# Mixture-of-experts stage with chunks of 8, 20, 24 and 12 token tiles instead of four of 16

**Profiler page.** How to read it: one execution, slowest core, us unless ns; L and a number is a source line. 1 busy time by engine, 2 the same in 40 slices (tenths; PEclk the granted TensorE clock), 3 DMA queues, 4 the chain that set the end, 5 groups by cost and what they waited for, 6 DMA issues and landing times. The chain is left out here.

```text
span 1588.9 us, 44297 instructions
## 1 busy us (share of the span) xinstructions
PE 1272.0 (80%) x16894; PEld 1022.9 (64%) x16894; DVE 970.5 (61%) x2461; ACT 839.3 (53%) x2146; POOL 696.8 (44%) x792
## 2 busy tenths in 40 slices
PE   5888988899589998879999997996229856959960
PEld 2566656666366665469889896885218855859860
DVE  2566666767488887147787787996306516535542
ACT  1455556556477887245545553565126743636640
POOL 2344344434243443027456472321340775773635
PEclk9999999999699999889899897998559987979985
DMA  3000000000100000083000001111312333534532
GB/s 43 26 25 21 26 25 26 22 26 9 56 21 22 21 21 22 0 223 86 4 3 4 3 4 33 35 39 28 99 53 68 103 100 100 151 108 137 148 92 66
DMA packets 144445, 83.40 MB, mean 52 GB/s; under 512 B 39104, under 2 KB 139008, under 8 KB 144256
## 3 DMA queue, kind: packets, MB, share of 16 engines
q1 hardware_dynamic: 127616, 59.75, 13.6%
q0 software_dynamic: 8192, 16.79, 3.7%
q10 hardware_dynamic: 8448, 4.20, 0.9%
HBM read 35.60 MB, written 40.89 MB: 48 GB/s over the span
## 5 line engine op out<-in xcount | busy, mean ns | idle before, releaser
L1168 POOL TENSOR_TENSOR pi_base<-pi_wy,pi_lin 128x320 f32<-128x320 f32 x192 | 159.4, 871 | 156.2 <-ACT pi_lin L1133 156.2
L524 POOL TENSOR_TENSOR wa_sc<-wa_sc,wa_mx 128x1024 f32<-128x1024 f32 x64 | 121.8, 1902 | 206.1 <-DVE wa_mx L339 206.1
L1817 POOL DMA_INDIRECT x_sorted<-moe_vn,moe_idx x128 | 124.7, 974 | 129.2 <-DVE moe_idx L1740 91.1
L1763 DVE SCALAR_TENSOR_TENSOR moe_act<-moe_g,moe_ws,moe_sil 128x256 f32<-128x256 f32 x184 | 80.4, 479 | 162.4 <-ACT moe_sil L1613 156.9
L1825 POOL DMA_INDIRECT moe_gb<-y_sorted,moe_idx x128 | 122.6, 958 | 104.5 <-DMA y_sorted<-moe_yo 48.5
L1558 PE MATMUL moe_y<-moe_ws,moe_act 128*128 128x128 f32 x736 | 100.9, 282 | 53.8 <-DVE moe_yo L1770 53.7
L1558 PEld LDWEIGHTS moe_y<-moe_ws,moe_act 128*128 128x128 f32 x736 | 98.2, 197 | 61.8 <-DVE moe_act L1763 56.8
L1148 DVE SCALAR_TENSOR_TENSOR pi_cub<-pi_ps,pi_wy 128x320 f32<-128x320 f32 x192 | 94.4, 492 | 64.1 <-ACT pi_lin L1133 45.4
L1132 ACT ACTIVATE pi_w<-pi_ps 128x256 f32<-128x256 f32 x192 | 87.0, 453 | 86.6 <-PE pi_ps L1073 86.6
L1607 ACT ACTIVATE moe_xT<-moe_tr 128x256 f32<-128x256 f32 x92 | 35.3, 384 | 157.5 <-PE moe_tr L1538 156.9
L1073 PE MATMUL pi_ps<-pi_wy 64*64 64x80 f32 x3072 | 112.6, 231 | 5.2 <-issue 5.2
(11 more groups left out here) (222 smaller groups left out, 3140.2 us busy)
## 6 DMA issues: line engine op xcount, KB each, us to landing
x_sorted<-pi_zeros SPq DMA_DIRECT2D x8, 1472.0 KB
moe_xr<-x_sorted SPq DMA_DIRECT2D x92, 128.0 KB
y_sorted<-moe_yo SPq DMA_DIRECT2D x92, 128.0 KB, 1.8
wa_x_in<-in_x ACTq DMA_DIRECT2D x16, 256.0 KB, 2.8
wa_kx<-wa_kT SPq DMA_DIRECT2D x256, 16.0 KB
q_scratch<-lm_qs SPq DMA_DIRECT2D x32, 128.0 KB
at_qT<-q_scratch SPq DMA_DIRECT2D x32, 128.0 KB, 2.1
out<-keep_t SPq DMA_DIRECT2D x32, 128.0 KB
```

The costliest lines, as they stand in the source:

```text
L524: pool.tensor_tensor(sc[u][:, :, :], sc[u][:, :, :], mx[u][:, :].unsqueeze(2).to_broadcast([P, HEADS, E]), ALU.subtract).then_inc(s["sub_d ...
L1168: pool.tensor_tensor(base[i][:, :, :], wy[i][:, :, :], lin[i][:, :, :], ALU.subtract).then_inc(s[f"base_done{i}"], 1)
L1817: pool.indirect_dma_start(out=x_sorted[c][:, :], out_offset=bass.IndirectOffsetOnAxis(ap=idx[:, k, CT * c + T:CT * c + T + 1], axis=0), in ...
```

**Timings so far.**

| | before |
|---|---|
| time of the profiled execution | 1590.64 us |
| its span | 1588.9 us |
| expert stage, from its first load to the end | 1106.9 to 1588.9 us |
| PE busy over the span | 1272.0 us (80%) |
| DVE busy | 970.5 us (61%) |
| ACT busy | 839.3 us (53%) |
| POOL busy | 696.8 us (44%) |
| scatters, L1817, x128 | 124.7 us busy, 129.2 us idle before |
| gathers, L1825, x128 | 122.6 us busy, 104.5 us idle before |

**Task.**

```python
def _L1_ffn_ref(x, Wg, bg, W1, b1, W2, b2):
    logits = jnp.einsum('bsd,de->bse', x, Wg) + bg
    topk_vals, topk_idx = jax.lax.top_k(logits, 2)
    topk_w = jax.nn.softmax(topk_vals, axis=-1)
    ...
    h = jnp.einsum('bsd,edf->bsef', x, W1) + b1
    a, g = jnp.split(h, 2, axis=-1)
    act = jax.nn.silu(a) * g
    expert_out = jnp.einsum('bsef,efd->bsed', act, W2) + b2
    return jnp.einsum('bse,bsed->bsd', weights_per_expert, expert_out)

t = t + _L1_ffn_ref(_ln_t(t), ...)
```

**Modification.** Chunks have 8, 20, 24 and 12 tiles (15, 27, 31 and 19 steps; 92 as before). The first two are both routed ahead of the loop, the second with the bank of `y_ps`; the third is routed from step 1, the fourth from step 17. The ring of gather buffers has 12 instead of 6, the sums stand at other steps, and the constants are loaded in another order with semaphores of their own. The order of scatters and gathers stays.

```diff
+CHUNKS = (8, 20, 24, 12)
-    CH, CT = 4, 16
-    SLOT_TILES = 2 * CT * P // ST + EXPERTS - 1
-    NT = CH * SLOT_TILES
+    CTS, SLOT_TILES = CHUNKS, [ct + EXPERTS - 1 for ct in CHUNKS]
+    CH, CTM, MT = len(CTS), max(CTS), max(CTS) // 2
+    FIRST = [sum(CTS[:c]) for c in range(CH + 1)]
+    BEGIN = [sum(SLOT_TILES[:c]) for c in range(CH + 1)]
+    NT = BEGIN[CH]
...
-    WS, XR, YO, GB = 3, 4, 3, 6
+    WS, XR, YO, GB = 3, 4, 3, 12
...
-        HALF = 12
+        ROUTED_FROM = {2: 1, 3: 17}
+        PUT_FROM = (BEGIN[2] - 6, BEGIN[2] + 10, BEGIN[3] + 7, STEPS)
+        def rt_bank(c):
+            return y_ps if c == 1 else rt_ps
...
         def finishing(i):
-            return [(c, q) for c in range(CH) for q in range(CT // 2)
-                    if i == min(SLOT_TILES * (c + 1) + 4 + 2 * q, STEPS - 1)]
+            return [(c, q) for c in range(CH) for q in range(CTS[c] // 2) if i == min(PUT_FROM[c] + (3 * q + 1) // 2, STEPS - 1)]
...
-            sp.dma_start(wg[:, :], a["L1_ffn_Wg"]).then_inc(s["c_loaded"], 16)
+            sp.dma_start(wg[:, :], a["L1_ffn_Wg"]).then_inc(s["wg_loaded"], 16)
...
-            pe.wait_ge(s["c_loaded"], CONSTS)
-            for g in range(4):
+            pe.wait_ge(s["wg_loaded"], 16)
+            for g in range(groups(0)):
                 transpose_rows(0, g)
-                if g:
-                    logits(0, g - 1)
-            logits(0, 3)
+            for g in range(groups(0)):
+                logits(0, g)
+            transpose_rows(1, 0)
+            transpose_rows(1, 1)
+            for g in range(groups(1)):
+                logits(1, g)
+                if g + 2 < groups(1):
+                    transpose_rows(1, g + 2)
             counts(0)
+            counts(1)
...
-            compare(0)
-            compare2(0)
-            ties(0)
-            ties2(0)
-            ranks(0)
-            choose(0)
-            place(0)
-            weigh(0)
+            for c in range(2):
+                compare(c)
+                compare2(c)
+                ties(c)
+                ties2(c)
+                ranks(c)
+                choose(c)
+                place(c)
+                weigh(c)
...
-                for j, part in enumerate((compare, compare2, ties, ties2, ranks, choose, place, weigh)):
-                    c = ahead(i, (6, 7, 7, 8, 8, 9, 10, 11)[j])
-                    if c is not None:
+                for part, j in ((compare, 2), (compare2, 3), (ties, 3), (ties2, 4), (ranks, 4), (choose, 5), (place, 6), (weigh, 7)):
+                    for c in part_ahead(i, j):
                         part(c)
```

More of the change, by code:

```diff
@@ L1052, in _ @@
             sp.wait_ge(s["zeroed"], 1)
-            for x_sorted in a["x_sorted"]:
+            for x_sorted, ct in zip(a["x_sorted"], CHUNKS):
+                n = ct + 7
                 for q in range(2):
-                    sp.dma_start(x_sorted[23 * P * q:23 * P * q + 23 * P, :].rearrange("(p r) d -> p r d", p=P), zeros[:, :].unsqueeze(1).to_broadcast([P, 23, P])).then_inc(s["x_cleared"], 16)
-            sp.wait_ge(s["x_cleared"], 16 * 8)
+                    sp.dma_start(x_sorted[n * P * q:n * P * q + n * P, :].rearrange("(p r) d -> p r d", p=P), zeros[:, :].unsqueeze(1).to_broadcast([P, n, P])).then_inc(s["x_cleared"], 16)
+            sp.wait_ge(s["x_cleared"], 16 * 2 * len(CHUNKS))
         def prod(i, n):
@@ L1390, in experts @@
         ones = sb("ones", [P, P])
-        seg = sb("seg", [P, EXPERTS * CT])
-        steps = sb("steps", [P, 32])
+        seg = sb("seg", [P, EXPERTS * TILES])
+        steps = sb("steps", [P, MT + max(SLOT_TILES)])
         nmr = sb("nmr", [P, TILES])
-        vn = [sb(f"vn{i}", [P, CT, P]) for i in range(CH)]
+        vn = [sb(f"vn{i}", [P, CTS[i], P]) for i in range(CH)]
         vT = [sb(f"vT{i}", [P, 4, P]) for i in range(2)]
[L1396 to L1403, removed]
+        lg_of = sb("lg", [P, CTM * EXPERTS])
+        gt_of, eq_of = sb("gt", [P, CTM * EXPERTS * EXPERTS]), sb("eq", [P, CTM * EXPERTS * EXPERTS])
+        rank_of, chosen_of = sb("rank", [P, CTM * EXPERTS]), sb("chosen", [P, EXPERTS * CTM])
+        oh_of, pick_of = sb("oh", [P, 2 * EXPERTS * CTM]), sb("pick", [P, 2 * EXPERTS * CTM])
+        top_of, slot_of = sb("top", [P, 2 * CTM]), sb("slot", [P, 2 * CTM])
+        gap, ex, den = sb("gap", [P, CTM]), sb("ex", [P, CTM]), sb("den", [P, CTM])
         wt = sb("wt", [P, 2, TILES])
-        incl, base = sb("incl", [P, EXPERTS, CT]), sb("base", [P, EXPERTS, CT])
-        full = sb("full", [P, EXPERTS, EXPERTS])
+        incl_of, base_of = sb("incl", [P, EXPERTS * CTM]), sb("base", [P, EXPERTS * CTM])
+        full = sb("full", [P, EXPERTS, MT])
         need, upto, off = sb("need", [P, EXPERTS]), sb("upto", [P, EXPERTS]), sb("off", [P, EXPERTS])
-        slot = sb("slot", [P, 2, CT])
         idx = sb("idx", [P, 2, TILES], U32)
-        past, own = sb("past", [P, SLOT_TILES, EXPERTS]), sb("own", [P, SLOT_TILES])
+        past, own = sb("past", [P, max(SLOT_TILES), EXPERTS]), sb("own", [P, max(SLOT_TILES)])
         expert = sb("expert", [P, NT], U32)
@@ new lines, in by_tile, with by_expert, pairs, both @@
+        def by_tile(buf, ct):
+            return buf[:, 0:ct * EXPERTS].rearrange("p (t e) -> p t e", t=ct)
+        def by_expert(buf, ct):
+            return buf[:, 0:ct * EXPERTS].rearrange("p (e t) -> p e t", e=EXPERTS)
+        def pairs(buf, ct):
+            return buf[:, 0:ct * EXPERTS * EXPERTS].rearrange("p (t e f) -> p t e f", t=ct, e=EXPERTS)
+        def both(buf, ct):
+            return buf[:, 0:2 * EXPERTS * ct].rearrange("p (k e t) -> p k e t", k=2, e=EXPERTS)
+        def groups(c):
+            return CTS[c] // 4
@@ new lines, in rt_bank, with chunk_of, order, rows_ahead @@
+        def rt_bank(c):
+            return y_ps if c == 1 else rt_ps
+        def chunk_of(i):
+            return max(c for c in range(CH) if i >= BEGIN[c])
+        def chunk_start(i):
+            return i in BEGIN[:CH]
+        def order(c):
+            return [(T + d, k) for T in range(0, CTS[c], 2) for k in range(2) for d in range(2)]
+        def rows_ahead(i, j):
+            return [(c, i - first - j) for c, first in ROUTED_FROM.items() if 0 <= i - first - j < groups(c)]
+        def part_ahead(i, j):
+            return [c for c, first in ROUTED_FROM.items() if i == first + groups(c) + j]
@@ L1439, in finishing @@
         def finishing(i):
-            return [(c, q) for c in range(CH) for q in range(CT // 2)
-                    if i == min(SLOT_TILES * (c + 1) + 4 + 2 * q, STEPS - 1)]
+            return [(c, q) for c in range(CH) for q in range(CTS[c] // 2) if i == min(PUT_FROM[c] + (3 * q + 1) // 2, STEPS - 1)]
         uses = {}
-        for g in range(4):
-            uses["r", 0, g] = len(uses)
+        for c in range(2):
+            for g in range(groups(c)):
+                uses["r", c, g] = len(uses)
@@ L1447, in experts @@
         for i in range(NT):
             uses["x", i] = len(uses)
-            for g in range(4):
-                c = ahead(i, 1 + g)
-                if c is not None:
-                    uses["r", c, g] = len(uses)
+            for c, g in rows_ahead(i, 1):
+                uses["r", c, g] = len(uses)
         def stored_all(eng, c):
             for q in range(YO):
-                n = len([i for i in range(SLOT_TILES * (c + 1)) if i % YO == q])
+                n = len([i for i in range(BEGIN[c + 1]) if i % YO == q])
@@ new lines, in _ @@
+            sp.dma_start(bg[:, :], bass.AP(tensor=a["L1_ffn_bg"].tensor, offset=0, ap=[[0, P], [1, EXPERTS]])).then_inc(s["rank_loaded"], 16)
+            sp.dma_start(lower[:, :, :], a["lower"]).then_inc(s["rank_loaded"], 16)
+            sp.dma_start(before[:, :], a["before"]).then_inc(s["sum_loaded"], 16)
+            sp.dma_start(ones[:, :], a["ones"]).then_inc(s["sum_loaded"], 16)
+            sp.dma_start(seg[:, :], a["seg"]).then_inc(s["c_loaded"], 16)
+            sp.dma_start(steps[:, :], a["steps"]).then_inc(s["c_loaded"], 16)
@@ L1466, in _ @@
             sp.dma_start(b2[:, :, :].rearrange("p e d -> p (e d)"),
                          bass.AP(tensor=a["L1_ffn_b2"].tensor, offset=0, ap=[[0, P], [1, EXPERTS * P]])).then_inc(s["c_loaded"], 16)
[L1468 to L1471, removed]
@@ L1477, in load @@
             def load(i):
-                c, j = divmod(i, SLOT_TILES)
+                c = chunk_of(i)
+                j = i - BEGIN[c]
                 if j == 0:
-                    sp.wait_ge(s[f"scattered{c}"], 16 * 2 * CT)
+                    sp.wait_ge(s[f"scattered{c}"], 16 * 2 * CTS[c])
                 if i >= XR:
@@ L1521, in logits @@
                 if g == 0:
-                    at_least(pe, s["routed"], c)
+                    at_least(pe, s["routed"], c if c > 1 else 0)
                 for q in range(4):
                     T = 4 * g + q
-                    m = pe.matmul(rt_ps[:, EXPERTS * T:EXPERTS * T + EXPERTS], vT[g % 2][:, q, :], wg[:, :], start=True, stop=True)
```

(94 more changed lines are left out.)

73 lines of the change are left out of this document (34 added, 39 removed).

**Forecast.** The bound was taken to alternate between TensorE and GpSimd's queue of 256 scatters and gathers. Terms 20 + 2 + 40 + 3 - 6 + 10 - 7 gave 62 us (1528 us), the queue about 80 (1510 us); forecast 1515 us, range 1497 to 1541.

**After the run.** Faster: a run takes 5.1% less time than it did.

The changed kernel takes 1506.58 us (median of 4 runs, 1504.76 to 1512.89) against 1588.91 us for the kernel before (median of 4 runs, 1584.45 to 1591.35): a ratio of 0.9492, 95% interval 0.9456 to 0.9528, or 82 us less. The forecast was 1515 us with a range of 1497 to 1541 us.

The account below looks back on a forecast made before the run.

Parts of the forecast that it names:

- The start: Before TensorE's first tile: 16 fewer scatter issues, 20 us, plus about 2 us for the earlier weight and smaller comparisons.
- the first counts would queue behind the second chunk's logits: At the start of the expert stage: a delay named against the 2 us gain, with no size of its own.
- The second chunk's 40 scatters hidden behind the first chunk's 15 tiles: Early loop: scatters take 51 us, the tiles with the third chunk's routing about 60 us, so the wait stays hidden or nearly.
- The stops: Middle of the loop: TensorE's stops of 25.9 and 17.0 us at sums with unissued gathers; 40 of 43 us go.
- The clock: TensorE's clock, 0.83 after the idle start against 0.99 later, has fewer stops to recover from: about 3 us gained.
- Longer comparisons and paced sums: In the loop: comparisons of 24 tiles, and second-chunk sums paced by gathers, lose about 6 us.
- The tail: After the loop: 32 gathers shrink to 24, worth 10 us, against about 7 us by which the last gather is pushed out.
- the push of the third chunk's 48: Near the end: 48 gathers take 60 us against TensorE's 56 us on the last chunk, pushing the last gather about 7 us.
- following GpSimd's queue forward: Whole expert stage: a second estimate, stepping through GpSimd's queue, gives about 80 us gained, 1510 us.
- the queue's figure: The estimate from following the GpSimd queue step by step: about 80 us gained, 1510 us.
- the routing term: In the loop: the term for longer comparisons of 24 tiles and sums paced by gathers, about 6 us lost.

**Why the prediction was right.**

The time fell by 82 us because TensorE stands still much less in the expert stage: mostly because the sums (VectorE adding the gathered rows to the tokens) were moved to steps at which their gathers have landed, and next because the first chunk is half as long. Moving the sums alone, in the otherwise unchanged kernel, took 47 us (ratio 0.9704). The changed kernel with four chunks of 16 tiles, and its sums placed for them, has a ratio of 0.9611: 15 us more come from what else was changed, the second chunk routed ahead of the loop, the ring of 12 gather buffers, the order of the loads and another pace of the sums. These steps are taken by ratio, beside kernels before on their own chips. The sizes 8, 20, 24 and 12 then bring the last 19 us (ratio 0.9492). Within the 15 us, only the ring was tried by itself: cut back to 6 buffers, the changed kernel took 11 us longer. What routing the second chunk ahead of the loop is worth by itself, no run shows.

Point by point, in traces cut at the same events (nmr, the first value that VectorE writes in the stage; the first scatter; TensorE's first transpose of sorted rows; its last result; the end):

- **The start: 22 us forecast** (16 fewer scatters at 1.27 us, and 2 us for the weight loaded first and smaller comparisons). Measured 18.7 us from first scatter to first transpose and 4.1 us ahead of it, 22.8 us. The first transposes start 2.1 us after nmr instead of 6.0 us. The forecast also said that the first counts would queue behind the second chunk's logits. VectorE's timeline after shows it: the choice is made by 1116.86 us, and the first instruction that needs the counts starts at 1126.48 us, after 8.38 us of waiting for TensorE. The first scatter waits behind it; no run has the counts ahead of those logits.

```profile
1116.64 0.22 DVE L1735 TENSOR_SCALAR moe_chosen<-moe_rank 128x64 f32<-128x64 f32 x1
...
1126.48 0.29 DVE L1757 TENSOR_TENSOR_SCAN moe_incl<-moe_seg,moe_rt 128x64 f32<-128x64 f32 x1 [8.38 <-PE moe_rt L1560]
```

- **The second chunk's 40 scatters hidden behind the first chunk's 15 tiles.** They were: TensorE's only wait of note for sorted rows is the 15.1 us ahead of the very first tile. The loop began at 1154.9 us, and GpSimd had issued them by 1207.2 us. The load of the second chunk's first rows was issued at 1208.46 us, and TensorE came to them at 1217.22 us, 62 us into the loop. The first rows of all were worked 2.3 us after their load, so about 6 us were to spare, by an estimate from these times; the 8.6 us that the comparisons cost (below) lie ahead of that point, so without them TensorE would have come to these rows about 2 us too early, by the same estimate: the hiding is real, but it was close.
- **The stops: 40 of 43 us forecast as gone.** Before, TensorE stood for 25.9 and 17.0 us while VectorE sat at sums whose gathers had not been issued. Both stops are gone: the longest wait for VectorE is 2.9 us, and all of them fell from 53.7 to 13.5 us, by 40.2 us. Of the 13.5 us, 9.7 us lie ahead of the first sum and stand behind the routing of later chunks. That the stops came from placement and not from volume of work is shown twice. With the sums moved alone the waits fell to 9.1 us with the gathers no earlier; and with the sums of the changed kernel put back to 4 steps after the end of their chunk, the old rule, a stop of 46.4 us came and the time rose by 50 us.
- **The clock: 3 us forecast, 8.4 us measured.** This term was too small. With the sums moved alone the same 1812 matmuls were busy for 287.9 instead of 296.3 us. In the kernel before, TensorE had stood 17.0 us at the second stop; the eight matmuls of `moe_y` right behind it took 2.04 us, and 1.05 us right ahead of it. The granted clock was 0.50 of full speed (1.2 of 2.4 GHz) from 1300 to 1325 us, over most of the first stop, and 1.00 from 1350 to 1400 us.

```profile
1394.83 1.05 PE L1558 MATMUL moe_y<-moe_ws,moe_act 128*128 128x128 f32 x8
...
1414.87 2.04 PE L1558 MATMUL moe_y<-moe_ws,moe_act 128*128 128x128 f32 x8 [17.04 <-DVE moe_yo L1770]
```

```profile
1300.00:1325.00 25.00, 4.44 (x20) 4.38 (x21) 4.87 (x14) 1.23 (x2) 19.07 (x20) 0.50 0.25 74
1350.00:1400.00 50.00, 46.09 (x291) 42.01 (x289) 25.55 (x69) 32.53 (x67) 35.67 (x37) 1.00 0.50 144
```

- **Longer comparisons and paced sums: 6 us forecast as lost, 10 us gained instead.** This is the step that failed. The loop is 58.6 us shorter than before; less the 40.2 us of waits and the 8.4 us of clock, 10.0 us of gain are left where a loss had been forecast. The forecast left out that 12 tiles fewer are routed within the loop: TensorE is busy for 281.1 us in it, with 1772 matmuls, against 287.9 us and 1812 with the sums moved alone, 6.8 us less. The loss that it named is there as well, in part inside the waits already counted. Sums paced by their gathers cost at most 3.8 us, the waits behind the first sum. The comparisons cost more. Results of TensorE leave VectorE 2.84 us apart where nothing stands between them; with the comparisons of 24 tiles and the table loads behind them they are 4.6, 6.6 and 6.0 us apart, 8.6 us lost in all:

```profile
1197.66 0.41 DVE L1814 TENSOR_TENSOR moe_yo<-moe_y,moe_b 128x256 f32<-128x256 f32 x1
...
1202.23 0.41 DVE L1814 TENSOR_TENSOR moe_yo<-moe_y,moe_b 128x256 f32<-128x256 f32 x1
...
1208.83 0.42 DVE L1814 TENSOR_TENSOR moe_yo<-moe_y,moe_b 128x256 f32<-128x256 f32 x1
...
1214.81 0.42 DVE L1814 TENSOR_TENSOR moe_yo<-moe_y,moe_b 128x256 f32<-128x256 f32 x1
```

  Before, with 16 tiles, the three gaps were 3.5, 5.7 and 4.8 us, 5.4 us lost, and three chunks of them.

- **The tail: 3 us forecast** (32 to 24 gathers, less the push of the third chunk's 48). Measured 1.1 us. The third chunk's gathers, which the forecast had pushing the last ones out, run from 1404.2 to 1464.3 us, while the last result is out at 1454.5 us: that result's store lands in 1.9 us, so the fourth chunk's gathers wait 8 us for their turn and not for their rows. Both halves of the forecast came about: 8 gathers fewer gave back 9.6 us, and the push took 7.3 us. From the last gather to the end it is 11.2 us instead of 9.8 us, which takes the rest.

The terms as summed gave 62 us, following GpSimd's queue forward gave 80 us, and the forecast took 75 us. The measured terms, 22.8, 40.2, 8.4, 10.0 and 1.1 us, add up to the 82.5 us between the two traces. What the sum lacked is the clock (5 us) and the sign of the routing term (16 us), less 2 us of tail. The 82 us lie nearest to the queue's figure, but the forecast gives no working for it, so that it came close cannot be put down to any one of its steps.

On the time from issue to landing of a gather: the trace after has 2.4 us at least and 2.7 us in the median.

```profile
DMA to landing us min/median/max: 2.4/2.7/3.7
```

The Trainium skill, page "DMA: Bandwidth & Descriptors", section "Anatomy of one DMA — SWDGE (gpsimd) path", gives a fixed 2.0 us plus the bytes over 436e3 per us, by which an estimate for the 64 KB of one gather is 2.15 us; the trace is a quarter of a microsecond or more above it, and the trace's figure is the one to use here.

ScalarE's exponential for a chunk routed within the loop stands between two table loads of 1.28 us, and for the 24-tile chunk silu starts right behind the second:

```profile
1205.60 0.22 ACT L1660 ACTIVATE moe_ex<-moe_gap 128x24 f32<-128x24 f32 x1 [3.21 <-DVE moe_gap L1744]
1205.84 1.28 ACT L1646 ACT_TABLE_LOAD   x1
1207.13 0.84 ACT L1646 ACTIVATE moe_sil<-moe_a,moe_ws 128x256 f32<-128x256 f32 x2
```

The Trainium skill, page "ScalarE activation tables: per-element evaluation and per-set limits", section "What a function is on this engine", puts two functions of different sets one table load of 1283 ns apart; the trace agrees.

**What to carry to other kernels.**

Where one engine consumes in program order what another produces in program order, find for each consumer step the time at which its input can be there, from the producer's queue, and put it just behind: two stops of TensorE, 43 us, went that way with no work removed, and sums placed about 40 us after their rows had landed cost 27 us, because the full ring held the producer's later work. Change sizes and placement together: the same formula for the steps of the sums that was good for 8, 20, 24 and 12 tiles was bad for four of 16. A first chunk that nothing hides should be small: 16 tiles instead of 8 in it cost 19.0 us of scatters. That the second should be as long as the first can hide is the reasoning behind the sizes, and no run varies it alone.

**What the runs showed that had not been expected.**

- The clock gave back more than the stops themselves suggest: with the sums moved alone, beside 44.6 us less of waiting for VectorE (53.7 to 9.1 us), 8.4 us came from the same matmuls running faster, with no other change.
- Six gather buffers instead of twelve did not lengthen the tail (49.6 against 50.4 us) and cost their 11 us in small waits within the loop: behind the first sum, TensorE waits 14.4 us for VectorE, against 3.8 us with twelve.
- Four chunks of 16 tiles, the first two routed ahead of the loop and the sums placed for them, give the shortest loop of all (292.1 us against 299.2 us), and lose more than that at the start: the first scatter comes 31.0 us after nmr instead of 24.7 us, and 16 more scatters cost 19.0 us.
